# Head softmax: the order of scores and value products on TensorE

**Trace summary.** The page is one execution under the profiler, slowest core; times in us unless marked ns, Lnnn a source line. Parts: engine busy times, 40 slices in busy tenths (PEclk is TensorE's granted clock), DMA queues, the critical chain, the costliest instruction groups (busy, mean ns, idle before and its releaser), DMA issues. The chain is left out here.

```text
span 5712.2 us, 70461 instructions
## 1 busy us (share of the span) xinstructions
PE 4502.0 (79%) x25718; PEld 1844.8 (32%) x25730; DVE 3736.0 (65%) x6102; ACT 2192.9 (38%) x3298; POOL 1802.8 (32%) x1155
## 2 busy tenths in 40 slices
PE   5887887637999878778999899978965666576775
PEld 2222222313222337322222222234433444344442
DVE  6787887564776130446777677722247998789885
ACT  1666665202466312434555445511112333233331
POOL 1101000020000000005656465510006877677772
PEclk7998998868899989979999899989987777678777
DMA  4111010002100003341020202030041000000000
GB/s 126 25 27 27 11 26 27 0 0 73 25 13 12 17 4 118 110 121 41 20 50 22 45 20 48 19 111 0 0 100 42 8 8 6 9 8 9 6 6 20
DMA packets 198889, 193.98 MB, mean 34 GB/s; under 512 B 66540, under 2 KB 170412, under 8 KB 197930
## 3 DMA queue, kind: packets, MB, share of 16 engines
q1 hardware_dynamic: 198570, 189.77, 12.8%
HBM read 123.53 MB, written 59.89 MB: 32 GB/s over the span
## 5 line engine op out<-in xcount | busy, mean ns | idle before, releaser
L1101 ACT ACTIVATE a2e_st<-ps,fp_cols 128x512 f32<-128x512 f32 (+1 forms) x832 | 546.5, 685 | 554.9 <-PE ps L978 554.7
L778 DVE TENSOR_REDUCE a2mx_part<-ps 128x1 f32<-128x512 f32 x1088 | 581.2, 569 | 238.4 <-PE ps L760 235.7
L2140 ACT ACTIVATE e_heads<-ps 128x1024 f32<-128x1024 f32 (+1 forms) x416 | 403.1, 1021 | 867.6 <-PE ps L2096 867.6
L903 POOL TENSOR_TENSOR a2acc<-a2acc,a2e_st 128x1536 f32<-128x1536 f32 (+1 forms) x176 | 618.8, 3516 | 326.0 <-ACT a2e_st L1101 323.8
L2193 POOL TENSOR_TENSOR sum_a<-e_heads 128x1024 f32<-128x1024 f32 (+1 forms) x208 | 487.4, 2343 | 704.3 <-ACT e_heads L2140 704.2
L2096 PE MATMUL ps<-max_top,neg_identb 128*128 128x512 bf16 (+1 forms) x832 | 297.0, 494 | 354.0 <-DVE max_top L2155 264.0
L2197 POOL TENSOR_TENSOR sum_a<-sum_a 128x512 f32<-128x512 f32 (+5 forms) x624 | 508.8, 815 | 48.9
L786 DVE CUSTOM_DVE_ANT_0 ps<-ps,pad_row 128x512 f32<-128x512 f32 (+1 forms) x816 | 458.6, 604 | 90.0 <-PE ps L760 77.7
L978 PE MATMUL ps<-a2q_st,a2k_st 128*128 128x512 f16 (+3 forms) x1664 | 494.6, 383 | 14.5 <-issue 9.7
L2176 DVE TENSOR_TENSOR e_heads<-e_heads,ps 128x2048 f32<-128x2048 f32 (+1 forms) x208 | 475.7, 2287 | 7.2
L1003 PE MATMUL ps<-a2e_st,a2v_st 128*64 128x512 f32 (+1 forms) x1664 | 449.8, 620 | 0.0
(11 more groups left out here) (362 smaller groups left out, 6831.6 us busy)
## 6 DMA issues: line engine op xcount, KB each, us to landing
w<-in_L_ffn_w SPq DMA_DIRECT2D x16, 1024.0 KB, 7.4
a2q_st<-scr_q SPq DMA_DIRECT2D x54, 256.0 KB, 4.8
a2k_st<-scr_k SPq DMA_DIRECT2D x15, 800.5 KB, 11.0
a2v_st<-scr_v SPq DMA_DIRECT2D x5, 1664.0 KB, 18.6
scr_k<-k_part SPq DMA_DIRECT2D x32, 256.0 KB, 2.4
scr_q<-q_part SPq DMA_DIRECT2D x32, 256.0 KB, 2.4
scr_o<-a2on SPq DMA_DIRECT2D x32, 256.0 KB, 2.2
attended<-scr_o SPq DMA_DIRECT2D x4, 2048.0 KB, 20.3
```

The costliest lines, as they stand in the source:

```text
L778: last = dve.tensor_reduce(to, src, AX.X, ALU.max)
L903: eng.tensor_tensor(a, first, e_st[0:kw, t % E_SLOTS, heads_, :], ALU.add).then_inc(mine, 1)
L1101: last = act.activation(to, src, ACT.Exp, scale=exp_scale[0:kw, :])
```

**Old kernel.**

| what | before |
|---|---|
| time, median of 3 runs (lowest, highest) | 5709.89 us (5704.1, 5716.18) |
| the profiled execution: its own time, its span | 5713.96 us, 5712.2 us |
| the head softmax, first to last product of VectorE (L2176) | 4327.2 to 5612.1 us |
| VectorE busy in stretches of 100 us inside the passes | 88.5 to 95.0 us |
| VectorE busy from 4940 to 5040 us, where the second pass begins | 63.77 us |
| TensorE busy in stretches of 100 us inside the passes | 65.8 to 71.4 us |
| granted TensorE clock in them, as a share of full speed | 0.73 to 0.83 |
| VectorE's idle time before the maxima by halves (L2160), waiting for scores | 18.7 us in 16 waits |

**Reference program.**

```python
scores = jnp.einsum('bhqd,bhkd->bhqk', qh, kh) / jnp.sqrt(D)    # 16 heads, D = 16
attn = jax.nn.softmax(scores, axis=1)                           # over the heads
heads = jnp.einsum('bhqk,bhkd->bhqd', attn, vh)
return _merge_heads(heads) @ Wo.T
```

**Modification.** In TensorE's program, the two halves of scores now come directly behind the subtraction, and the value products of unit u - 3 behind the scores. Nothing else differs; every wait stays with its instruction.

```diff
                 for u in range(UNITS + LAG):
                     if u < UNITS:
                         subtract(u)
-                    if u >= LAG:
-                        values(u - LAG)
                     for g in (2 * u + SLOTS, 2 * u + SLOTS + 1):
                         if g < 2 * UNITS:
                             scores(g)
+                    if u >= LAG:
+                        values(u - LAG)
```

**Estimate beforehand.** The prediction took VectorE, the engine with the least idle time, to bound the head softmax, waiting some 105 us that TensorE's order could give back; 43 + 30, about 70 us, gave 5640 us, range 5600 to 5695.

**Effect.** The kernel now needs 1.4% less time.

The changed kernel took 5627.43 us (median of 4 runs, 5625.82 to 5631.69) against 5709.1 us before (4 runs, 5704.1 to 5716.18): a ratio of 0.9857, with a 95% interval of 0.984 to 0.9874, that is 72 to 91 us saved. The profiled execution took 5625.82 us, with a span of 5624.1 us.

What follows compares the result with a forecast made beforehand.

Steps and rivals of the forecast that it cites:

- The path: Per head-softmax unit, maximum, subtraction, first half's exponential, scores, next maximum: the change shortens it; VectorE idled 1.63 us at low clock.
- The turns: At the 14 turns of a query tile, VectorE's waits, an estimated 43 us, should go almost whole.
- The ordinary units: Of VectorE's other 60 us of waits half, 30 us, goes; at low clock the values hold up the next subtraction.
- The sum: Over the head softmax, 43 us at the turns plus 30 us elsewhere, about 70 us saved: 5640 us.
- The strongest way to the other side: TensorE idles behind the subtraction, clock falls, values delay subtractions 40 us, half the turns lost: about 5730 us; slower 0.09.

**Why the prediction was right, and where its sizes were off.**

The main cause: VectorE was the engine with the least idle time in the head softmax (92 and 91% busy in the two passes), and what it waited for were scores that stood in TensorE's program behind value products that nobody needed yet. With the scores first, its waits at the maxima fell, away from the start of the two passes, from 98.6 us to 8.2 us. Of the 98.6 us, 43.7 lay at the 14 turns, where a new query tile begins and its value products wait until ScalarE has copied out the tile before, and 54.9 in the other, ordinary units. With them fell the time, from 5709.1 to 5627.43 us.

- *The path.* The prediction followed a path of maximum, subtraction, first half of the exponential, scores, next maximum, and had the value products on it only by their place. That held: with the products put behind the first half of scores and ahead of the second the kernel took 5628.45 us, the same as the change. Only the first half lies on the path.
- *The turns.* The prediction put VectorE's waits at the turns at 43 us and let them go "almost whole". Held as a sum of waits: 43.7 us became 2.4. With the value products put ahead of the scores again at these 14 places alone the kernel took 5659.57 us, so the turns are worth 32 us on top of the new order elsewhere; with the scores first at the turns alone, and the old order elsewhere, it took 5654.07 us against 5708.17 for the kernel before, so they are worth 54 us on top of the old order. The prediction took one number for both, as if the two parts just added up.
- *The ordinary units.* The prediction put their waits at 60 us and let half of them go. This is the mis-sized term: 30 us were counted, and the waits fell by 49 (54.9 to 5.8). It kept the other half because at the low clock, where the value products take 1.94 us instead of 1.08, TensorE would stand still some 0.4 us behind the subtraction, so that the products end behind the next maximum and hold up its subtraction. They do: behind a low-clock unit the subtraction started 0.38 us after the maximum that it waits for. But VectorE has a reciprocal and a product, 0.95 + 2.29 us, to do between two maxima, and the path from subtraction to scores fits in there but for a few tenths; what was left for VectorE was 0.15 us in most of the 35 waits. The delay costs more only where low-clock units follow one another: from one subtraction to the next TensorE then took 5.96 us (4487.21 - 4481.25), while VectorE takes 5.51 us from maximum to maximum without a wait (4873.15 - 4867.64), and the maximum waited 0.48 us. That came at three places; elsewhere, away from the ends of the passes, low-clock units stood alone. In time the ordinary units are worth 49 us where the turns keep the old order (5708.17 to 5659.57 us), but 27 where the turns have the new one (5654.07 to 5627.43). That the 30 lies near the 27 is luck, as the price by which it was halved was hardly paid.
- *The sum.* 70 us were expected, and 81.7 measured (72 to 91 by the interval); 5640 us against 5627.43. With the measured 41 and 49 us in its two terms the sum would have been 90 us, some 8 more than the medians show. The profiled executions differ by 88.1 us, as their waits do by 91.2, and single runs of the kernel before spread from 5703 to 5718 us, so the remainder stays open.
- *The strongest way to the other side*, a lower clock because TensorE idles behind the subtraction, didn't come: the granted clock in the passes went from 0.78 and 0.76 to 0.83 and 0.79. Nor does the gain need the higher clock: the kernel with the products between the two halves of scores has it at 0.78.

What the low clock does for the old order was shown apart: with products of zeros added to keep TensorE busy, the kernel before, in its old order, ran at a granted clock of 0.93 and 0.92, its ordinary waits fell from 54.9 to 16.9 us, and it took 5666.79 us, 41 us less than before. So ordinary units waited mostly because at the low clock the subtraction and the value products, both ahead of the scores, take 1.89 and 1.94 us instead of 1.04 and 1.08. With the products out of the way, as in the changed kernel, the slow subtraction by itself mostly left waits of 0.15 us. That the waits at the turns also lower the clock for the units between them is only argued, from the kernel with the new order at the turns alone (a clock of 0.82 and 0.81, and 21 us less of ordinary waits); how they do so wasn't isolated.

**What to carry to other kernels.**

Where an engine that works in order has two pieces of work ready, put first the one whose result the busiest engine waits for next, and behind it what is only needed later; waits that have nothing to do with the first (here the output copy) then stop costing. A wait that the new order adds to TensorE costs nothing as long as it fits behind work that the busiest engine has anyway: compare it with that work before charging it. And don't add up the gains of two places in one stage: repairing the turns alone was worth 54 us here and the ordinary units alone 49, but both together 82.

**What the hardware showed that was not expected.**

TensorE work that does nothing for the result made the old kernel faster: 940 products of zeros, 244.7 us of TensorE's time, raised the granted clock in the passes from 0.78 and 0.76 to 0.93 and 0.92, and the kernel fell from 5708.17 to 5666.79 us. The mean value product of a full key tile went from 355 ns to 297 ns. Putting the scores ahead of the value products at 14 places in 208 units, which took away VectorE's long waits there, also raised the clock, to 0.82 and 0.81.
